# Sorting steps spread over the chunks of the dense layers, and a row of column numbers made by another engine

### What is the reference?

```
edge_index = stack([src, dst])
x = layernorm(x + L0(x))   # two graph convolutions with degree norms, batch norm, relu, log-softmax
x = layernorm(x + L1(x))   # agg = segment_sum(x[src], dst); relu([x, agg] @ W1 + b1) @ W2 + b2
x = layernorm(x + L2(x))   # two relation layers: ccorr(x[col], rel[type]) @ W, summed by row, batch norm, tanh
x = layernorm(x + L3(x))   # segment_sum(h[src], dst) @ W + b, batch norm, elu
```

### What was edited?

- The iota on GpSimd and the signal `columns_made` are gone. VectorE makes `iota16` at the end of its part of the stage between, from the 128 column numbers of `iota` in four pieces, adding 0, 128, 256 and 384.
- `STEPS_IN`, the steps in each chunk, gives the layers 25, 21 and 18 steps in place of 21, 25 and 18.
- `STEPS_AT` says after which block a chunk's steps are multiplied: after 7, 17 and 31 where it has three, after 5, 13, 21 and 34 where it has four. Numbers from 25 on mean ahead of a `third`.
- `ones_up_to` makes one-hots up to two steps beyond those of chunk c+1 (in layer 2: c+2) before VectorE waits for the projection of chunk c, also into the next layer.

```diff
-STEPS_IN = ((3,) * 7, (4, 3, 4, 3, 4, 3, 4), (4, 4, 4, 3, 3, 0, 0))
+STEPS_IN = ((4, 4, 3, 4, 3, 4, 3), (3,) * 7, (4, 4, 4, 3, 3, 0, 0))
+STEPS_AT = {0: (), 3: (7, 17, 31), 4: (5, 13, 21, 34)}
...
-        @block.gpsimd
-        def _(pool):
-            nc.gpsimd.iota(iota16[:], pattern=[[1, WC]], base=0, channel_multiplier=0).then_inc(columns_made.sem, 1)
...
-                dve.wait_ge(columns_made.sem, 1)
+                for first in range(0, WC, P):
+                    w = min(P, WC - first)
+                    link(nc.vector.tensor_scalar(iota16[:, first:first + w], iota[:, 0:w], float(first), None, ALU.add))
...
-                            if s % 3 == 2 and sorting:
+                            if sorting and s == STEPS_AT[len(steps[c])][-len(sorting)]:
                                 sort_products(pe, sorting.pop(0))
...
                         for s in range(BLOCKS):
+                            if sorting and s + BLOCKS == STEPS_AT[len(steps[c])][-len(sorting)]:
+                                sort_products(pe, sorting.pop(0))
                             mm = third(s, slice(to, to + w), adj(s, c), s % 2, s >= BLOCKS - 2)
...
-                    for step in [k for c in range(behind) for k in steps[c]] if steps is not None else ():
-                        sort_ones(dve, step)
+                    if steps is not None:
+                        ones_up_to(dve, steps[behind - 1].stop + ONES_RING)
                     for c in range(CHUNKS):
                         first, w, blocks = chunk(c)
-                        for step in steps[c + behind] if steps is not None and c + behind < CHUNKS else ():
-                            sort_ones(dve, step)
+                        if steps is not None and c + behind < CHUNKS:
+                            ones_up_to(dve, steps[c + behind].stop + ONES_RING)
...
+        def ones_up_to(dve, past):
+
+            for step in range(begun_ones[0], min(past, SORT_STEPS)):
+                sort_ones(dve, step)
+            begun_ones[0] = max(begun_ones[0], min(past, SORT_STEPS))
+
+        begun_ones = [0]
```

More of the change, by code:

```diff
@@ L594, in gnn_stack @@
         base_spread = psum[:, 6 * BANK:6 * BANK + PAIRS]
-        columns_made = signal("columns_made")
         def move_keys(link, by):
@@ L601, in move_keys @@
                 link(nc.vector.scalar_tensor_tensor(keys, base_spread, by * float(BLOCKS), keys, ALU.mult, ALU.add))
-        block = Stage(running[0])
-        @block.gpsimd
-        def _(pool):
-            nc.gpsimd.iota(iota16[:], pattern=[[1, WC]], base=0, channel_multiplier=0).then_inc(columns_made.sem, 1)
         send_records(FIRST_SENT, HC)
```

### What did one profiled run look like?

The page is one execution under the profiler, slowest core; times in us unless marked ns, Lnnn a source line. Parts: engine busy times, 40 slices in busy tenths (PEclk is TensorE's granted clock), DMA queues, the critical chain, the costliest instruction groups (busy, mean ns, idle before and its releaser), DMA issues.

```text
span 3339.3 us, 43437 instructions
## 1 busy us (share of the span) xinstructions
PE 2045.3 (61%) x12631; PEld 1588.5 (48%) x12632; DVE 1638.4 (49%) x4094; ACT 1324.1 (40%) x3259; POOL 1987.7 (60%) x2031
## 2 busy tenths in 40 slices
PE   0038878656748586555655555656666666666657
PEld 0027644323324375555655555535555555555544
DVE  7939999744453432222222222345444454444452
ACT  4249876200121074433534334244334353334322
POOL 0777777202212377777777777277777777777700
PEclk9555565667768655555555555578777787777778
DMA  1000000073400132222222222153222323223271
GB/s 37 1 1 2 2 2 2 7 130 62 56 4 2 46 77 55 52 54 52 53 53 53 54 52 49 43 134 84 78 78 79 79 78 78 79 77 78 61 169 38
DMA packets 172646, 183.05 MB, mean 55 GB/s; under 512 B 68506, under 2 KB 145414, under 8 KB 171667
## 3 DMA queue, kind: packets, MB, share of 16 engines
q1 hardware_dynamic: 100801, 99.30, 13.7%
q0 software_dynamic: 64960, 78.47, 9.5%
q10 hardware_dynamic: 6656, 2.40, 0.3%
HBM read 153.41 MB, written 26.60 MB: 54 GB/s over the span
## 4 chain that ended last, share of the span: by engine, by line
POOL 40%; issue 17%; DVE 16%; PE 15%; DMA 5%; ACT 3%; DVEq 1%; SPq 1%; PEldq 0%; ACTq 0%; PEld 0%; POOLq 0%
POOL adj_again_middle L1615 37%; PE psum L1168 4%; DVE adj L691 4%; DVE oh_dst L720 3%; POOL sorted_edges L295 3%; DMA adj_again_middle<-gather_table,gidx_s 3%; PE psum L1735 2%; PE psum L1164 2%; DVE adj_again_middle L1687 2%; DMA sorted_edges<-block_rows,run_rows 2%; ACT sq_src L659 1%; PE psum L1771 1%; PE psum L1406 1%; ACT oh_src L671 1%; DMA l_v<-in_L_gnn_beta 1%
## 5 line engine op out<-in xcount | busy, mean ns | idle before, releaser
L1615 POOL DMA_INDIRECT adj_again_middle<-gather_table,gidx_s x1568 | 1505.4, 960 | 555.3 <-issue 468.4
L1687 DVE TENSOR_TENSOR adj_again_middle<-adj_again_middle,psum 128x256 f32<-128x256 f32 x1176 | 442.1, 417 | 1141.5 <-DMA adj_again_middle<-gather_table,gidx_s 830.6
L1735 PE MATMUL psum<-rel_parts,oh_t 128*128 128x96 bf16 (+1 forms) x4704 | 564.9, 288 | 709.9 <-DVE adj_again_middle L1687 558.5
L1655 ACT ACTIVATE adj_again_middle<-cst,lo_s 128x125 f32<-128x125 f32 x1664 | 527.1, 388 | 1071.8 <-PE psum L1771 1068.2
L1735 PEld LDWEIGHTS psum<-rel_parts,oh_t 128*128 128x128 bf16 x4704 | 415.8, 127 | 828.6 <-issue 581.2
L1771 PE MATMUL psum<-adj_again_middle,oh_s 128*125 x3328 | 739.0, 381 | 23.7 <-issue 16.7
L1771 PEld LDWEIGHTS psum<-adj_again_middle,oh_s 128*125 128x125 f32 x3328 | 662.5, 288 | 48.8 <-issue 42.6
L295 POOL DMA_INDIRECT sorted_edges<-rec,row_i x392 | 393.2, 1003 | 213.2 <-issue 127.1
L766 PE MATMUL psum<-oh_dst,oh_src 128*125 128x300 bf16 (+2 forms) x784 | 337.3, 522 | 73.0 <-DVE oh_dst L720 55.2
L1427 POOL DMA_INDIRECT sorted_edges<-block_rows,run_rows x64 | 86.7, 1355 | 377.9 <-ACT block_rows L1416 266.5
L1659 ACT ACTIVATE oh_s<-adj_again_middle,cst 128x500 f32<-128x500 f32 x416 | 296.1, 712 | 13.6
(11 more groups left out here) (408 smaller groups left out, 1388.8 us busy)
## 6 DMA issues: line engine op xcount, KB each, us to landing
tb<-sorted_types SPq DMA_DIRECT2D x392, 128.0 KB, 3.2
adj_again_middle<-gather_table,gidx_s POOLq DMA_INDIRECT x1568, 2.5
adj_saved<-adj SPq DMA_DIRECT2D x6, 2734.4 KB
adj_again_middle<-adj_saved SPq DMA_DIRECT2D x3, 2734.4 KB
sorted_edges<-rec,row_i POOLq DMA_INDIRECT x392
adj_again_last<-adj_saved SPq DMA_DIRECT2D x2, 2734.4 KB
adj_again_first<-adj_saved SPq DMA_DIRECT2D x1, 2734.4 KB
adj_saved<-adj SPq DMA_DIRECT2D x6, 317.4 KB
```

The costliest lines, as they stand in the source:

```text
L1615: nc.gpsimd.indirect_dma_start(gx[g % DEEP][:, k, :], None, table_d[d], bass.IndirectOffsetOnAxis(ap=gidx_s[:, t:t + 1], axis=0),).then_in ...
L1655: sq = nc.scalar.activation(sq_s[:, k, :], iota[:, 0:LO], ACT.Square, bias=lo_s[:, t:t + 1], scale=-1.0)
L1687: mul = v.tensor_tensor(part_prod[:, u * SUB:(u + 1) * SUB, s, :].rearrange("p g (a f) -> p g a f", a=2), rows[:, :, s * d // 2:(s + 1) * ...
L1735: mm = nc.tensor.matmul(ps_rel[:, k * RS:k * RS + W], oh_t[g % (AHEAD + 1)][:, (u * SUB + k) * P:(u * SUB + k + 1) * P], rel_parts[:, s, : ...
```

### How fast was the old version?

| | us |
|---|---|
| median of 3 runs | 3346.01 (3328.13 to 3346.45) |
| the profiled execution | 3341.13 |
| its span in the trace | 3339.3 |
| busy in the span: PE, PEld, DVE, ACT, POOL | 2045.3, 1588.5, 1638.4, 1324.1, 1987.7 |

### What happened to the run time?

Faster: a run takes 2.9% less time than it did.

| | median us (range) | ratio to before (95% interval) |
|---|---|---|
| before | 3341.38 (3328.13 to 3346.45, 4 runs) | |
| changed | 3238.15 (3237.27 to 3241.18, 4 runs) | 0.9706 (0.9689 to 0.9724) |

The kernel before has one more run here than ahead of the prediction, hence the other median. The change saves 103 us of the medians, 100 of the two profiled spans (3339.3 and 3239.1 us).

The account below looks back on a forecast made before the run. GpSimd's gathers and their issue were taken to bound the edge passes, so savings ahead move the end one for one. -42 + 0 - 38 - 19 = -99 us; 3341 - 99 = 3242, range 3212 to 3278.

Parts of the forecast that it names:

- Part one: Column numbers made on VectorE: counting starts at 170.3 us, not 214.9; -42 us, bounds -38 and -45.
- Layer 0: First dense layer: 15.7 us of waits go, but scatter landings become late instead; 0 us, bounds -4 and +10.
- Layer 1: Second dense layer: chunk 6 starts 31 us earlier, the tail is 7 us shorter; -38 us, bounds -46 and -28.
- Layer 2: Third dense layer: two chunks with three steps at 12.8 us each, fewer waits; -19 us, bounds -15 and -21.
- The signs to look for: Expected in the trace: earlier counting and layers, `placed` waits from 67 to some 12 us, clock in layers 1 and 2 above 0.85.
- Scatters slowed by the one-hots: Rival in the layers: scatters take 4.4 us each in place of 3.3; -75 us in all, 3266; chance 0.13.
- Layer 0's added steps at the save's pace: Rival: layer 0's four added steps wait at 10.3 us per scatter; +30 us, 3272; chance 0.04.
- Counting not earlier: Rival: another wait holds the counting's start, so only the sorting steps' change gains; -57 us, 3284; chance 0.04.
- one-hots as late: Rival: the layers' one-hots stay as late as they are; only -42 us, 3299; chance 0.04.
- empty: Rival: both parts of the change bring nothing; 3341 us; chance 0.03.
- the slow clock: Rival: the clock stays at 1.2 GHz through the layers; slower by 63 us, 3404; chance 0.02.
- part two: The sorting steps in the three layers: one-hots made ahead, products spread, steps shared anew; only this part gains -57 us.

Follow-up runs that it names:

- columns alone: The kernel before with only the row of column numbers made by VectorE, sorting steps as before: 3296.08 us, ratio 0.9874.
- 28 rows: The changed kernel with 28 sets of rows of blocks in place of six: 3190.12 us, ratio 0.9556.
- later saves: The changed kernel, six rows of blocks, with the saves of the adjacency matrix one layer later, none beside layer 0: 3218.99 us, ratio 0.9647.
- old shares: The changed kernel with 21, 25 and 18 steps in the layers as before, in place of 25, 21 and 18: 3244.05 us, ratio 0.9714.

### Why was the prediction right, point by point?

The prediction said 3242, 3212 to 3278; 3238.15 was measured. By the traces the sum was -100 for -99. That it is so close is in part luck: layer 1 gained 5 us less than its term, and part one, layer 0 and layer 2 together 5.7 more.

- **Part one, -42.** The counting starts at 170.6 (170.3 predicted), the layers 42.8 earlier, and *columns alone* measures -42. VectorE's four pieces took 1.26 us for the 1.0 assumed. The stages behind it lost 1.5 us for the 2.5 set aside; the slower `oh_dst` is there, 391 ns. The last send starts 7 us earlier than before, where at most 1 us of delay had been allowed for.
- **Layer 0, 0.** It took 121.3 us from start to start for 124.0. The step behind it, that the landing takes the place of the one-hots, is what *28 rows* and *later saves* show: without it the layer has 87 us. So the added steps cost about what the vanished waits gave; *old shares*, without them, has a layer 0 of 105.3 us. The landing of scatter 18 was expected at 811.9 less 42, 770; scatter 19, which waits for it, started at 767.16. The 10.3 us between scatters beside the save were misread: in the trace before, too, numbers 0 and 5 of layer 0 start 58.8 us apart, 11.8 each, for 11.6 now. It did no harm, since layer 0's term rests on the 13 scatters behind the save, and those kept their 3.3 us.

```profile
702.55 1.89 POOL L1427 DMA_INDIRECT sorted_edges<-block_rows,run_rows  x1 [95.06 <-ACT block_rows L1416]
...
761.35 1.77 POOL L1427 DMA_INDIRECT sorted_edges<-block_rows,run_rows  x1 [10.36 <-ACT block_rows L1416]
```

- **Layer 1, -38, measured -32.9: the one term that was off**, and within its bounds of -46 to -28. Chunk 4 was put at 887, 63.7 us into the layer; it started at 67.5. The two chunks of 12.3 took 12.6 each and the tail 24.6 for 23.8: +3.8, +0.6 and +0.8 are the 5 us. So the chunks ahead of chunk 4 were mis-sized, though the landings came when the prediction had put them: those of scatters 25 to 28 let the copies 31 to 34 pass from 822.1 to 833.5, 44 to 56 us into the layer, for 47 to 57. Chunk 3, behind them, took 16.6 us. It waited 2.28 us for its third one-hots, and after that wait its 19 matmuls with the low parts took 4.38 us, for 2.30 in chunk 4, which had not waited. The prediction has no price for this chunk alone, so the 3.8 us can't be split further. It also had the late landings hold only the second post; they held the first by 9.29 us. VectorE waited again for TensorE before the second post began, and no run shows what this cost. The third products of a chunk waited 0 and 1.52 us in chunks 4 and 5, for 2 assumed.
- **Layer 2, -19.** -21.2 to the first gather, -19.4 to its last post by the trace; a chunk with three steps took 12.9 for 12.8, at a clock of 0.95. TensorE's waits for `placed` are gone.
- **The signs to look for.** Layers' starts 42.8, 45.5 and 78.4 us earlier, for 42, 42 and 80; `placed` 9.9 us for 12, all in layer 1. Wrong was the clock of layer 1: 0.79, and the text had said above 0.85. TensorE waited 11.6 us for copies in chunk 2 and 9.9 for `placed` in chunks 3, 5 and 6; with the waits for copies gone the clock is 0.86 (*28 rows*).
- **The rivals.** *Scatters slowed by the one-hots*: excluded. The mean instruction of the 64 scatters fell from 1355 to 1086 ns, the longest is 1.88 us, and from number 6, at 724.19, to number 19, at 767.16, they are 3.3 us apart as before. By the rule of the Trainium skill's page SBUF — State Buffer, section "SBUF: two separate sides", they could have been held up more; no row here has one held as the 4.10 us of the earlier trace rows. *Layer 0's added steps at the save's pace*: the slow spacing reached to scatter 5, not to 14. *Counting not earlier*, *one-hots as late*, *empty* and *the slow clock* are excluded by 170.6, by 9.9 us of waits, and by clocks of 0.84, 0.79 and 0.95.

### What carries over to other kernels?

When a wait is removed, follow the ring behind it: here one-hots and landings were late at nearly the same time, and the larger ring that was worth 4 us without the change was worth 48 with it. The lead of two steps paid only once TensorE spaced its products so that two of them cover the time in which VectorE is busy with a post; part two was worth 57 to 59 us, its lead alone 15 and its spread alone 19. And moving steps from layer 1 to layer 0 made no difference as long as landings set the length of layer 0.

### What did the runs show that was not expected?

- A scatter of the sorting steps lands far later beside a bulk store. In the changed kernel, 656 to 730 us, beside 170 GB/s of saving; then *later saves* in the same stretch, without it (median us from issue to landing at the end):

```profile
sorted_edges<-block_rows,run_rows POOLq DMA_INDIRECT x8, 9.8
```

```profile
sorted_edges<-block_rows,run_rows POOLq DMA_INDIRECT x21, 2.2
```

  The Trainium skill, DMA: Bandwidth & Descriptors, section "Queues, rings and completion order", has a DMA engine take turns between queues by packets, and lets a semaphore's increment land only after all earlier writes of that engine, whatever their queue. Both would fit what is seen; neither was tried as the cause.
- The gathers' span varied by 11 us (2035.9 to 2047.0) over the traces of eleven kernels with the same instructions in it. What sets it is open.
